# A mixture-of-experts first layer on quarter arrays, with its bias added by VectorE

**Profile.** The page is one execution under the profiler, slowest core; times in us unless marked ns, Lnnn a source line. Parts: engine busy times, 40 slices in busy tenths (PEclk is TensorE's granted clock), DMA queues, the critical chain, the costliest instruction groups (busy, mean ns, idle before and its releaser), DMA issues.

```text
span 211.8 us, 4704 instructions
## 1 busy us (share of the span) xinstructions
PE 169.6 (80%) x1707; PEld 130.1 (61%) x1707; DVE 144.3 (68%) x579; ACT 67.3 (32%) x126; POOL 70.1 (33%) x76
## 2 busy tenths in 40 slices
PE   0017663998899978877799988988999999999970
PEld 0012323997699957666588977886865555566660
DVE  0569997546675999999988778687425466555340
ACT  0007816000465534565343461561003111011100
POOL 4000940042100266565753222008400344443341
PEclk9999675799999999999889999999999999999998
DMA  5999995000699994000002970001172311110120
GB/s 136 245 241 266 286 402 217 0 2 0 198 288 230 293 428 179 2 3 3 3 3 65 223 161 0 2 3 38 48 186 56 75 42 46 49 40 19 37 59 19
DMA packets 8331, 24.31 MB, mean 115 GB/s; under 512 B 3010, under 2 KB 5773, under 8 KB 7861
## 3 DMA queue, kind: packets, MB, share of 16 engines
q1 hardware_dynamic: 7318, 22.00, 36.3%
q0 software_dynamic: 992, 2.02, 3.5%
HBM read 21.10 MB, written 2.91 MB: 113 GB/s over the span
## 4 chain that ended last, share of the span: by engine, by line
PE 50%; DVE 32%; DMA 6%; issue 5%; DVEq 1%; ACT 1%; POOL 1%; SPq 1%; POOLq 1%
PE ps L689 10%; PE ps L712 7%; DVE region_tokenizer L801 6%; PE ps L468 6%; DVE work L917 6%; DMA region_tokenizer<-xk_dram 5%; PE ps L582 4%; PE ps L499 4%; PE ps L739 4%; DVE work L906 3%; PE ps L512 3%; PE ps L701 3%; DVE work L903 2%; PE ps L531 2%; PE ps L522 2%
## 5 line engine op out<-in xcount | busy, mean ns | idle before, releaser
L689 PE MATMUL ps<-region_experts,work 96*64 (+1 forms) x64 | 22.4, 492 | 0.2
L691 PE MATMUL ps<-second_up_w,work 96*64 96x384 f32 (+1 forms) x64 | 22.4, 492 | 0.0
L1297 ACT ACTIVATE work<-ps 128x768 f32<-128x768 f32 x8 | 6.5, 810 | 47.2 <-PE ps L691 47.2
L468 PE MATMUL ps<-region_tokenizer 120*128 120x192 f32 (+1 forms) x80 | 15.4, 366 | 4.9 <-DVE region_tokenizer L801 4.9
L512 PE MATMUL ps<-cst,pblk 128*72 128x128 f32 x96 | 13.0, 290 | 6.3 <-POOL pblk L1358 6.3
L712 PE MATMUL ps<-region_experts,work 128*64 x96 | 17.0, 329 | 0.5 <-DVE work L1125 0.5
L468 PEld LDWEIGHTS ps<-region_tokenizer 120*128 120x128 f32 (+1 forms) x80 | 13.7, 205 | 6.0 <-issue 5.8
L714 PE MATMUL ps<-second_down_w,work 128*64 128x192 f32 x96 | 17.1, 329 | 0.0
L1397 POOL DMA_INDIRECT work<-acc_scratch,row_i x8 | 10.8, 1344 | 16.0 <-DMA out_dram<-work 13.8
L917 DVE MATCH_REPLACE8 work<-work 128x36 f32<-128x36 f32 x96 | 15.9, 177 | 0.0
L1405 POOL DMA_INDIRECT out_dram<-work,row_i x8 | 7.9, 990 | 22.7 <-DVE work L1134 20.2
(11 more groups left out here) (175 smaller groups left out, 450.1 us busy)
## 6 DMA issues: line engine op xcount, KB each, us to landing
region_experts<-w_dram SPq DMA_DIRECT2D x2, 2304.0 KB
region_experts<-w_dram SPq DMA_DIRECT2D x1, 4608.0 KB, 29.4
region_tokenizer<-pk_dram SPq DMA_DIRECT2D x5, 576.0 KB, 15.6
wq_s<-wqkv_dram SPq DMA_DIRECT2D x1, 2304.0 KB, 19.2
region_tokenizer<-xk_dram SPq DMA_DIRECT2D x4, 540.0 KB, 7.6
xg_scratch<-work SPq DMA_DIRECT2D x2, 388.0 KB
region_experts<-w1c_dram SPq DMA_DIRECT2D x2, 384.0 KB, 4.6
work<-xg_scratch SPq DMA_DIRECT2D x8, 96.0 KB, 2.1
```

The costliest lines, as they stand in the source:

```text
L468: mm = nc.tensor.matmul(ps[o:o + rows(t), PROJ_BANK[t], 0:D], xc[0:ROWS, s, t * P:t * P + rows(t)], weff[0:ROWS, s, :], start=(s < parts), ...
L689: nc.tensor.matmul(ps[0:GS, c, 0:384], xT[par][0:n, k, 0:GS], w[0:n, bass.ds(e, 1), cols], start=(k == 0), stop=(k == 1))
L691: mm = nc.tensor.matmul(ps[GS:P, c, 0:384], xT[par][0:n, k, GS:P], wb1[par][0:n, k, cols], start=(k == 0), stop=(k == 1))
```

**Timings so far.**

| | before |
|---|---|
| time, median of 3 runs | 214.03 us (212.9 to 214.21) |
| the profiled execution: time, span | 213.62 us, 211.8 us |
| busy share of the span: TensorE, VectorE, ScalarE, GpSimd | 80%, 68%, 32%, 33% |
| chain that ended last: TensorE, VectorE, DMA | 50%, 32%, 6% |
| GELU of a tile (line 1297), 128 x 768 | 810 ns each |
| granted TensorE clock, mean | 0.956 of full speed |

**Reference program.**

```python
xt = x.reshape(-1, d)                                  # 576 x 192
route_prob = softmax(xt @ Ws + bs)
p = max(route_prob); routes = argmax(route_prob)
h = gelu(einsum('td,edf->tef', xt, W1) + b1)           # 192 -> 768
out = einsum('tef,efd->ted', h, W2) + b2               # 768 -> 192
common = out[:, 0, :]
sel = out of the routed expert
final = where(routes == 0, common * scaling, p * sel + (1 - p) * common)
```

**Patch.** The first layer contracts 128 + 64 values instead of 96 + 96, and there is no bias row. The second chunk, 64 deep, is held twice as wide: the weights of columns 0 to 383 on partitions 0 to 63, those of columns 384 to 767 on partitions 64 to 127, and the tile's last 64 input values are loaded twice, so that their transpose lies on both halves of the partitions. Its four matmuls (two groups by two column halves) each use a quarter of the array. VectorE copies this second chunk for the first group too (`second_up` has three copies). VectorE adds the bias from PSUM into SBUF (`add_bias`), ScalarE applies GELU in place and takes over the copy of the transposed hidden layer from VectorE (`hidden_out`, before `hT_out`). The bias rows of a tile are loaded by ScalarE's DMA queue, broadcast over 64 partitions a group, into four buffers (`load_bias`).

```diff
             sp.dma_start(w2s[:, COMMON], w2[:, 0]).then_inc(common_down_in, 16)
-            sp.dma_start(w1b[0:DH, 0:COMMON], w1[DH:D, 1:EXP]).then_inc(w1_in, 16)
-            sp.dma_start(w1b[DH:DH + 1, 0:COMMON], b1[:, 1:EXP]).then_inc(w1_in, 16)
+            sp.dma_start(w1b[:, :, :], w1d).then_inc(w1_in, 16)
...
-            sp.dma_start(w1a[0:DH, 0:COMMON], w1[0:DH, 1:EXP]).then_inc(w1_in, 16)
+            sp.dma_start(w1a[:, 0:COMMON], w1[0:P, 1:EXP]).then_inc(w1_in, 16)
...
-                sp.dma_start(xg[s % 2][:, 0, :], xg_dram[s * P:(s + 1) * P, 0:D]).then_inc(xg_in[s % 2], 16)
+                sp.dma_start(xg[s % 2][:, 0, 0:D], xg_dram[s * P:(s + 1) * P, 0:D]).then_inc(xg_in[s % 2], 16)
+                sp.dma_start(xg[s % 2][:, 0, D:D + DC], xg_dram[s * P:(s + 1) * P, P:D]).then_inc(xg_in[s % 2], 16)
...
                 for k in range(2):
-                    mm = nc.tensor.transpose(ps[0:DH, (4, 7)[par], k * P:(k + 1) * P],
-                                             xg[par][:, 0, k * DH:(k + 1) * DH], const("ident"))
+                    mm = nc.tensor.transpose(ps[:, (4, 7)[par], k * P:(k + 1) * P],
+                                             xg[par][:, 0, k * P:(k + 1) * P], const("ident"))
...
-                wait(pe, f1_ev, s)
+                wait(pe, biased, s)
                 for c in range(2):
                     cols = slice(c * 384, (c + 1) * 384)
-                    for k, (n, w) in enumerate(((DH, w1a), (DH + 1, w1b))):
-                        nc.tensor.matmul(ps[0:GS, c, 0:384], xT[par][0:n, k, 0:GS],
-                                         w[0:n, bass.ds(e, 1), cols], start=(k == 0), stop=(k == 1))
-                        mm = nc.tensor.matmul(ps[GS:P, c, 0:384], xT[par][0:n, k, GS:P],
-                                              wb1[par][0:n, k, cols], start=(k == 0), stop=(k == 1))
+                    nc.tensor.matmul(ps[0:GS, c, 0:384], xT[par][:, 0, 0:GS],
+                                     w1a[:, bass.ds(e, 1), cols], start=True, stop=False)
+                    nc.tensor.matmul(ps[GS:P, c, 0:384], xT[par][:, 0, GS:P],
+                                     wb1[par][:, 0, cols], start=True, stop=False)
+                lo, hi = slice(0, DC), slice(DC, P)
+                for out_, x, w in ((ps[0:GS, 0, 0:384], xT[par][lo, 1, 0:GS], wb1[par][lo, 1, 384:768]),
+                                   (ps[0:GS, 1, 0:384], xT[par][hi, 1, 0:GS], wb1[par][hi, 1, 384:768]),
+                                   (ps[GS:P, 0, 0:384], xT[par][lo, 1, GS:P], wb1[par][lo, 1, 0:384]),
+                                   (ps[GS:P, 1, 0:384], xT[par][hi, 1, GS:P], wb1[par][hi, 1, 0:384])):
+                    mm = nc.tensor.matmul(out_, x, w, start=False, stop=True)
...
             def second_up(s):
-                e = dve.value_load(texi[0:1, 2 * s + 1:2 * s + 2], min_val=0, max_val=EXP - 2)
+                first = dve.value_load(texi[0:1, 2 * s:2 * s + 1], min_val=0, max_val=EXP - 2)
+                second = dve.value_load(texi[0:1, 2 * s + 1:2 * s + 2], min_val=0, max_val=EXP - 2)
                 wait(dve, f1_mm, s - 1)
-                for k, (n, w) in enumerate(((DH, w1a), (DH + 1, w1b))):
-                    ins = nc.vector.tensor_copy(wb1[s % 2][0:n, k, :], w[0:n, bass.ds(e, 1), :])
-                ins.then_inc(wb1_ready, 1)
+                nc.vector.tensor_copy(wb1[s % 2][:, 0, :], w1a[:, bass.ds(second, 1), :])
+                nc.vector.tensor_copy(wb1[s % 2][:, 1, 0:384], w1b[:, bass.ds(second, 1), :])
+                nc.vector.tensor_copy(wb1[s % 2][:, 1, 384:768], w1b[:, bass.ds(first, 1), :])\
+                    .then_inc(wb1_ready, 1)
...
-            def hT_out(s):
-                dve.wait_ge(f2T_mm, s + 1)
-                wait(dve, f2_mm, s - 1)
-                b = hidden_bank(s)
-                nc.vector.tensor_copy(hT[s % 2].rearrange("p (c m) n -> p c (m n)", c=2),
-                                      ps[:, b:b + 2, 0:384]).then_inc(f2T_ev, 1)
+            def add_bias(s):
+                par = s % 2
+                dve.wait_ge(f1_mm, s + 1)
+                dve.wait_ge(bias_in[s % 4], 32 * (s // 4 + 1))
+                wait(dve, f2T_mm, s - 1)
+                nc.vector.tensor_tensor(out=hs[par].rearrange("p (c m) n -> p c (m n)", c=2), in0=ps[:, 0:2, 0:384],
+                                        in1=b1_t[s % 4].rearrange("p (c n) -> p c n", c=2), op=ALU.add)\
+                    .then_inc(biased, 1)
...
                     xT_out(0)
                     xT_out(1)
+                    add_bias(0)
...
             for s in range(TILES):
+                if s + 1 < TILES:
+                    add_bias(s + 1)
                 if s + 2 < TILES:
                     second_up(s + 2)
                     xT_out(s + 2)
                 if 1 <= s < TILES - 1:
                     y_out(s - 1)
-                hT_out(s)
                 if 1 <= s < TILES - 1:
                     second_down(s + 1)
...
+            def gelu(s):
+                act.wait_ge(biased, s + 1)
+                nc.scalar.activation(hs[s % 2], hs[s % 2], ACT.Gelu).then_inc(f1_ev, 1)
+            def hidden_out(s):
+                act.wait_ge(f2T_mm, s + 1)
+                wait(act, f2_mm, s - 1)
+                b = hidden_bank(s)
+                nc.scalar.activation(hT[s % 2].rearrange("p (c m) n -> p c (m n)", c=2),
+                                     ps[:, b:b + 2, 0:384], ACT.Copy).then_inc(f2T_ev, 1)
+            def load_bias(s):
+                wait(act, biased, s - 3)
+                for g in range(2):
+                    e = act.value_load(texi[0:1, 2 * s + g:2 * s + g + 1], min_val=0, max_val=EXP - 2)
+                    act.dma_start(b1_t[s % 4][GS * g:GS * g + GS, :],
+                                  b1[0, bass.ds(e + 1, 1), :].broadcast_to([GS, FF])).then_inc(bias_in[s % 4], 16)
+            act.wait_ge(texp_done, 1)
+            for s in range(4):
+                load_bias(s)
+            gelu(0)
             for s in range(TILES):
-                act.wait_ge(f1_mm, s + 1)
-                wait(act, f2T_mm, s - 1)
-                nc.scalar.activation(hs[s % 2].rearrange("p (c m) n -> p c (m n)", c=2), ps[:, 0:2, 0:384],
-                                     ACT.Gelu).then_inc(f1_ev, 1)
+                if s + 1 < TILES:
+                    gelu(s + 1)
+                hidden_out(s)
+                if s + 4 < TILES:
+                    load_bias(s + 4)
```

More of the change, by code:

```diff
@@ L17 @@
 D = 192
-DH = D // 2
+DC = D - 128
 XL = 8
@@ L101, in constants, with build @@
     return t
-def build(nc, xk, pk, ph, lnw, lnb, pb, wqkv, scale, wout, bout, ws, bs, w1, w1c, b1, w2, b2, b1c, consts, out):
+def build(nc, xk, pk, ph, lnw, lnb, pb, wqkv, scale, wout, bout, ws, bs, w1, w1d, w1c, b1, w2, b2, b1c, consts, out):
     fp32 = mybir.dt.float32
@@ L151, in build @@
         w1a = region_experts[:, 0:EXP * FF].rearrange("p (e f) -> p e f", e=EXP)
-        w1b = region_experts[:, EXP * FF:2 * EXP * FF].rearrange("p (e f) -> p e f", e=EXP)
-        w2s = region_experts[:, 2 * EXP * FF:A_W].rearrange("p (e m d) -> p e m d", e=EXP, m=FM)
+        W1B, W2, BT = EXP * FF, EXP * FF + (EXP + 1) * FF // 2, EXP * FF + (EXP + 1) * FF // 2 + EXP * FM * D
+        w1b = region_experts[:, W1B:W1B + COMMON * FF // 2].rearrange("p (e f) -> p e f", e=COMMON)
+        w1b_common = region_experts[:, W1B + COMMON * FF // 2:W2]
+        w2s = region_experts[:, W2:BT].rearrange("p (e m d) -> p e m d", e=EXP, m=FM)
+        b1_t = [region_experts[:, BT + i * FF:BT + (i + 1) * FF] for i in range(4)]
         cst = sb("cst", [P, CONST_W])
@@ L240, in build @@
         at = 0
-        xg = [take2(D, "p (a d) -> p a d", a=1) for _ in range(2)]
+        xg = [take2(D + DC, "p (a d) -> p a d", a=1) for _ in range(2)]
         xT = [take2(2 * P, "p (k n) -> p k n", k=2) for _ in range(2)]
@@ L329, in build @@
         ag_in = [sem(f"common_in{i}") for i in range(2)]
+        bias_in = [sem(f"expert_bias_in{i}") for i in range(4)]
+        biased = sem("expert_bias_added")
         empty_set, wb1_ready, wb2_ready, bias4_mm, bias4_ev, sq4_mm = (sem(n) for n in (
@@ L374, in _ @@
             sp.dma_start(w1a[:, COMMON], w1c[:, 0]).then_inc(common_up_in, 16)
-            sp.dma_start(w1b[:, COMMON], w1c[:, 1]).then_inc(common_up_in, 16)
+            sp.dma_start(w1b_common, w1c[:, 1]).then_inc(common_up_in, 16)
             sp.dma_start(w2s[:, COMMON], w2[:, 0]).then_inc(common_down_in, 16)
-            sp.dma_start(w1b[0:DH, 0:COMMON], w1[DH:D, 1:EXP]).then_inc(w1_in, 16)
-            sp.dma_start(w1b[DH:DH + 1, 0:COMMON], b1[:, 1:EXP]).then_inc(w1_in, 16)
+            sp.dma_start(w1b[:, :, :], w1d).then_inc(w1_in, 16)
             sp.dma_start(w2s[:, 0:COMMON], w2[:, 1:EXP]).then_inc(w2_in, 16)
             sp.wait_ge(v_mm, PAIRS)
-            sp.dma_start(w1a[0:DH, 0:COMMON], w1[0:DH, 1:EXP]).then_inc(w1_in, 16)
+            sp.dma_start(w1a[:, 0:COMMON], w1[0:P, 1:EXP]).then_inc(w1_in, 16)
```

(29 more changed lines are left out.)

**Effect.** The edit cost 1.4% of the run time.

| | before | changed |
|---|---|---|
| time, median of 5 runs | 213.76 us (212.9 to 214.21) | 216.85 us (216.07 to 220.25) |
| ratio to before | | 1.0145, interval 1.0116 to 1.0173 |
| the same, timed again beside the experiments below | 213.63 us | 215.62 us; 1.0093, interval 1.0066 to 1.012 |

The change makes the kernel slower, by 2 to 3 us. The first profiled execution of the changed kernel was a disturbed one (220.25 us), so the rows here are of the second timing (time 215.6 us, span 213.8 us), and every ratio is of undisturbed runs alone, while medians are of all runs.

A forecast was written before the change was run, and what follows sets the result against it. It took the expert stage to be bound by TensorE: 0.65 us saved on tile 0, 1.1 lost at the start, 3.9 saved on tiles 2 to 7, net 3.5, half a microsecond put back: 211.0 us, range 208.9 to 214.0.

The forecast's parts named there:

- Two of eight slots go: First layer of each tile: four quarter-array matmuls overlap, so two slots go, saving about 0.65 us a tile, 5.2 for eight.
- half a microsecond: Whole kernel: put back onto the forecast time for imperfect overlap of the quarter-array matmuls, against a net gain of 3.5 us.
- VectorE keeps up in the steady tiles: Behind each first layer: VectorE's sequence takes 3.0 us, within TensorE's 3.27 us of other work, so steady tiles hold, barely.
- The strongest way to slower: VectorE sequence 4.5 us, not 3.0, from costlier half copies and register loads: 6.45 us a tile, kernel 217 us.
- TensorE waits about 1.8 us ahead of tile 2: Between first layers of tiles 1 and 2: no second layer fills the gap, so TensorE waits about 1.8 us.
- the stretch around it: End of tile 0's first layer to tile 2's start: about 6.1 us instead of 5.0, 1.1 lost.

**Why the prediction was wrong.**

The prediction was 211.0 us, a gain of 3 us. The changed kernel was slower, 216.85 us against 213.76, and 215.62 against 213.63 when timed again.

The main cause: the start of the expert stage, not its tiles. Up to the first layer of the fourth tile the changed kernel falls 4.4 us behind, by TensorE's timeline; from there to the end it gains 2.2 us. Two things that the change brought cause most of the loss, and both were undone on the chip: bias loads that delay the first rows, and a longer sequence on VectorE ahead of tile 2. With the bias loaded once and early (one expert's bias for all groups) the kernel took 212.59 us; with the copy of the third tile's weights moved ahead, 213.15 us; with both, 211.25 us, 1.2% below the kernel before (without the bias loads of the stage, and so without their work). The loads are not the whole miss: with them out of the way, the time from the start of the common experts' second layer, ahead of the tiles, to the end of the span was 0.8 us below the kernel before (66.50 and 67.29 us), where 3 had been forecast.

Point by point:

- *Two of eight slots go, 0.65 us a tile.* The mechanism was right, the size was not: a first layer takes 2.24 us instead of 2.73, 0.49 us saved, and a tile 5.52 us instead of 6.00. The quarter part holds TensorE for 0.80 us, where the last two slots of the first layer took 0.74 before, and from the last half-array slot to the first quarter it is 0.43 us, not 0.32. The Trainium skill, "TensorEngine Tiling (Array Packing)", Key Properties, has it that changing the tiling mode drains TensorE; the trace fits this, with 0.11 us more at this change, but no run tests it. Over the eight tiles, at full clock, that is 3.7 us instead of 5.2 (first layers of 21.7 us before, 18.0 with the bias loaded early); half a microsecond had been put back for this.
- *VectorE keeps up in the steady tiles.* Right: the bias addition took 958 ns, the half copies 354, and the chain runs over TensorE alone from tile 3 on. The strongest way to slower that was named, a VectorE sequence of 4.5 us, did not happen; the time ended on that side by another way. (The 6.45 us a tile given for it is 0.2 short of its own terms: a first layer of 2.15 us and 4.5 us behind it make 6.65.)
- *TensorE waits about 1.8 us ahead of tile 2.* Right: 2.0 us, on VectorE's bias addition, 0.47 us of register loads, three copies and the xT copy. Moving the three copies of tile 2's weights ahead cut it to 0.5 us. But the stretch around it, from the end of tile 0's first layer to the start of tile 2, was put at 6.1 us and takes 6.7 at full clock (with the bias loaded early).
- *The bias loads were given no price.* This step failed. ScalarE's queue issues eight of them, 1.5 MB, while the routed rows are scattered and read back. A scatter then lands in 4.1 us instead of 2.6, the 96 KB row loads in 3.0 instead of 2.1 (median), the first in 4.0, and the first layer of tile 0 starts 1.4 us later than with the bias loaded early (14.43 and 13.06 us from the start of the common experts' second layer). The Trainium skill, "DMA: Bandwidth & Descriptors", Issuing engines are not separate DMA queues, says that transfers issued by different engines run on the same 16 DMA engines and interleave; the trace agrees, with the row loads back at 2.1 us without those loads. Holding the loads until the rows were in removed the row wait but brought the bias late, 215.22 us.
- *The common experts ahead of the tiles were taken as untouched.* This step failed too: the copies of tile 0's weights, now three behind two register loads, stand in VectorE ahead of the copy that TensorE's first common bias term waits for; that wait grew from 0.4 to 1.2 us. The register loads are the larger part: VectorE's idle time ahead of the copies grew from 1.05 to 1.78 us, the copies themselves from 1.02 to 1.09. With the bias loaded early the wait is still 1.3 us. It was not undone by itself.
- *TensorE's clock was taken as full.* It fell to a mean of 0.57 for 4 us right behind the row wait: the slots of tile 0 took 0.63 us instead of 0.32, and its first layer 3.65 us instead of 2.24 at full clock, 1.4 us lost. In the two traces with the bias loaded early the clock was full throughout the stage; in all five with bias loads in the stage it fell once or twice, behind the row wait or behind the 2 us wait. That the waits cause the fall was not tested by itself.

The sum by the timeline, from the start of that second common layer on: 1.0 us for VectorE ahead of the tiles, 1.4 for the late rows, 1.4 for the clock at tile 0, 2.0 for the wait ahead of tile 2 with its handovers, less 3.6 saved in the tiles: +2.2 us, as the trace shows (+2.17). What stays open is how the clock's loss divides between the two causes. By the ratios, undoing one gives 1.5%, the other 1.6% and both 2.1%; in single traces of the stage the gains add (2.96, 1.65 and 4.53 us), with the clock's loss on the side of the bias loads.

**What to carry to other kernels.**

Price a new transfer where it is issued, not only by its bytes over the stage: see which latency-bound transfer is in flight at that moment, because the rows read back from DRAM set the start of everything behind them. A stage's pipeline has to be costed at its first tiles as well as in its steady state, since the work that hides a longer chain on another engine is missing there. And if TensorE gets short waits at a point where it had none, reckon with a clock that falls behind them: here it did in all five traces with bias loads in the stage, at 1.1 to 1.4 us in each first layer that it met, and in neither of the two without.

**What the runs showed of the hardware.**

Behind a wait of TensorE of 0.9 us the granted clock was below full (0.57 from 158 to 162 us), but in a second trace of the same kernel a wait of 0.8 us at that place left it at 1.00, and the fall came behind one of 2.0 us (0.57 from 168 to 172 us). With the bias loaded early, and so no row wait, a wait of 2.0 us left it at 1.00; with the bias loads held until the rows were in, a wait of 2.0 us behind one of 0.6 did not (0.61). Eight loads of 192 KB, each of which spreads one row of 3 KB over 64 partitions, took 8.9 us to issue on ScalarE's queue, 1.1 us each. About half of that are the register loads between them: one issued alone took 0.48 us, while SyncE issued its row loads at about 0.43 us each. Four fp32 matmuls on quarter arrays overlapped: eight instructions of 384 columns in 0.80 us, where a half-array slot of two instructions takes 0.32, which would make 1.28 with two at a time.
